# Group loops written out, and row, one-hot and quotient slots by the group's number modulo three

## What was changed

Every loop over groups is written out on every engine (`Fori` is gone), so that group numbers, slices and the values that semaphores are waited for are constants. A row slot in stages 0 and 1 is the group's number modulo three, one in stages 2 and 3 modulo five as before; one-hot and quotient slots are the number modulo three. The waits follow: a slot waits for the group three before. SyncE loads the quotients of group g + 6 where it loaded those of g + 5, between the indices of g + 5 and the store of g. Increments that only primed a counter for the loops are dropped, as is one `nop` per group of GpSimd.

```diff
 SOFT = (0, 3)
...
-READ0 = 4
-TURN0 = 3
-SLOT_BEFORE = [[(-1, 3), (-1, 4), (-1, 2), (0, 0), (0, 1)]] * 2 + [[(-1, s) for s in range(5)]] * 2
+RS = [3, 3, 5, 5]
 JB = 9
...
 
-        def hot(l, s):
+        def hot(l, g):
 
             n = NT * C[l] * P // 2
...
 
-        def row_slot(l, s):
-
-            w, i = ROWW[l], ROW_SLOT[l][s]
+        def row_slot(l, g):
+
+            w, i = ROWW[l], g % RS[l]
             space, o = rows_big, i * G * w
             if l < 2 and i == 2:
                 space, o = spare_big[:, :, :].rearrange("p a c -> p (a c)"), NK * 96 if l == 0 else 0
...
-            def store_rows(l, g, s):
+            def store_rows(l, g):
                 sp.wait_ge(scanned[l], 2 * g + 3 if l == 0 else g + 2)
-                sp.dma_start(run_store(l, g), row_slot(l, s)).then_inc(row_stored[l][s], 16)
-
-            def load_srow(l, g, s):
-
-                if not isinstance(g, int) or g >= 2:
-                    sp.wait_ge(hot_ready[l], g - 1)
-                sp.dma_start(srow16(l, s), quot_tab[bass.ds(g * G + GP[l], C[l]), :].rearrange("c e -> (c e)")
-                             .partition_broadcast(NP)).then_inc(srow_loaded[s], 16)
+                sp.dma_start(run_store(l, g), row_slot(l, g)).then_inc(row_stored[l][g % U], 16)
+
+            def load_srow(l, g):
+
+                if g >= NG:
+                    return
+                if g >= HR:
+                    sp.wait_ge(hot_ready[l], g - HR + 1)
+                sp.dma_start(srow16(l, g), quot_tab[g * G + GP[l]:(g + 1) * G, :].rearrange("c e -> (c e)")
+                             .partition_broadcast(NP)).then_inc(srow_loaded[g % U], 16)
 
...
-                    for s in range(U):
-                        load_indices(l, s, s)
+                    for g in range(U):
+                        load_indices(l, g)
                     if l == 3:
                         sp.wait_ge(ern_ready, 2)
                         store_er()
                 else:
                     sp.wait_ge(quot_stored, 16)
                 sp.wait_ge(split_ready[l], 1)
-                load_srow(l, 0, 0)
-                load_srow(l, 1, 1)
+                for g in range(HR):
+                    load_srow(l, g)
                 if l == 3:
                     load_er(2)
-                for s in range(2, U):
-                    load_srow(l, s, s)
+                for g in range(HR, U):
+                    load_srow(l, g)
                 if l == 0:
                     load_er(1)
-                with nc.sync.Fori(1, IT) as it:
-                    for s in range(U):
-                        load_indices(l, it * U + s, s)
-                        load_srow(l, it * U + s, s)
-                        store_rows(l, it * U + (s - U), s)
-                for s in range(U):
-                    store_rows(l, NG - U + s, s)
+                load_srow(l, U)
+                for g in range(NG):
+                    if g + U < NG:
+                        load_indices(l, g + U)
+                    load_srow(l, g + U + 1)
+                    store_rows(l, g)
...
                     scatter_er(1)
-                    for s in range(2, U):
-                        gather_group(0, 16, s)
                 elif l == 3:
                     scatter_er(2)
-                with nc.gpsimd.Fori(0 if l else 1, IT) as it:
-                    for s in range(U):
-                        gather_group(l, it * 16 + 16, s)
+                for g in range(0 if l else 2, NG):
+                    gather_group(l, g)
 
                 for s in range(U):
...
+            def put_mask(l, g):
+
+                if g >= U:
+                    act.wait_ge(filled[l], fills(g - U, 1))
+                nc.scalar.copy(mask[:, g % U, :, 0:C[l]], place[:, :, g, CM - C[l]:CM]).then_inc(mask_ready[l], 1)
+
+            def wait_slot(l, g):
+
+                if g >= RS[l]:
+                    act.wait_ge(row_stored[l][(g - RS[l]) % U], stores(g - RS[l]))
+                if g >= RS[l] - 1:
+                    act.wait_ge(row_read[l], g - RS[l] + 2)
...
-                def act_group(it, s):
-                    g = it * U + s
-                    if not isinstance(g, int) or g + 3 < NG:
-                        put_mask(l, g + 3, s + 3)
+                for g in range(NG):
+                    if g + 3 < NG:
+                        put_mask(l, g + 3)
                     if l in SOFT:
-                        weigh_rows(l, it, s)
+                        weigh_rows(l, g)
                     elif l == 1:
-                        multiply_rows(it, s)
-
-                with nc.scalar.Fori(0, IT - 1) as it:
-                    for s in range(U):
-                        act_group(it, s)
-                for s in range(U):
-                    act_group(IT - 1, s)
...
-                    def round_of(it, s):
-                        fetch(*later(it, s, 2), 0)
-                        turn(*later(it, s, 1))
-                        fetch(*later(it, s, 2), 1)
-                        dots(*later(it, s, 1))
-
-                    for n in range(2):
-                        fetch(0, n, 0)
-                        fetch(0, n, 1)
-                    turn(0, 0)
-                    dots(0, 0)
-                    with nc.tensor.Fori(0, IT - 1) as it:
-                        for s in range(U):
-                            round_of(it, s)
-                    for s in range(U):
-                        round_of(IT - 1, s)
+                    for g in range(2):
+                        fetch(g, 0)
+                        fetch(g, 1)
+                    turn(0)
+                    dots(0)
+                    for g in range(NG):
+                        fetch(g + 2, 0)
+                        turn(g + 1)
+                        fetch(g + 2, 1)
+                        dots(g + 1)
                 else:
-                    with nc.tensor.Fori(0, IT) as it:
-                        for s in range(U):
-                            fetch(it, s, 0)
-                            fetch(it, s, 1)
+                    for g in range(NG):
+                        fetch(g, 0)
+                        fetch(g, 1)
 
...
-            def wait_hot(l, it, s):
-
-                dve.wait_ge(srow_loaded[s], it * 16 + 16 * (IT * l + 1))
-                dve.wait_ge(fetched[l][1], it * U + s + 1)
-
...
+            def wait_hot(l, g):
+
+                dve.wait_ge(srow_loaded[g % U], loads(l, g))
+                if g >= HR:
+                    dve.wait_ge(fetched[l][1], g - HR + 1)
...
-                dve.wait_ge(fetched[l][q], g + (1 if q == 0 else 3))
+                dve.wait_ge(fetched[l][q], g + 1)
...
-            def run_groups(group, marks):
-
-                with nc.vector.Fori(0, IT - 1) as it:
-                    step.enter(it, U * marks)
-                    for s in range(U):
-                        group(it, s)
-                step.leave(IT - 1)
-                for s in range(U):
-                    group(IT - 1, s)
...
-            def multiply_first(it, s):
-
-                it, s = it + s // U, s % U
...
+            def multiply_first(g):
+
+                if g >= NG:
                     return
-                before, of = SLOT_BEFORE[1][s]
-                dve.wait_ge(row_stored[1][of], it * 16 + 16 * (before + 2))
+                s = g % U
+                if g >= RS[1]:
+                    dve.wait_ge(row_stored[1][(g - RS[1]) % U], stores(g - RS[1]))
                 dve.wait_ge(filled[1], fills(g, 1))
-                dve.wait_ge(gathered[s], it * (16 * GP[1]) + rows_in(1))
-                link(v.tensor_copy(weights_ps, gauss[:, 0:1, bass.ds(g * G, G)]))
-                link(v.tensor_tensor(row_slot(1, s)[:, :, 0:D], ring[:, s, :, :],
+                dve.wait_ge(gathered[s], rows_in(1, g))
+                link(v.tensor_copy(weights_ps, gauss[:, 0:1, g * G:(g + 1) * G]))
+                link(v.tensor_tensor(row_slot(1, g)[:, :, 0:D], ring[:, s, :, :],
                                      weights_ps.rearrange("p a j -> p j a").broadcast_to([P, G, D]), ALU.mult))
 
-            def sum_rows(it, s):
...
             def loop_rows():
 
-                def group(it, s):
-                    sum_rows(it, s)
-                    multiply_first(it, s + 1)
-
                 first_fills(1, 3)
-                multiply_first(0, 0)
-                run_groups(group, (G - 1) + 2 * (NB - 1) + 2)
+                multiply_first(0)
+                for g in range(NG):
+                    sum_rows(g)
+                    multiply_first(g + 1)
 
             def loop_max():
 
                 first_fills(2, 3)
-                run_groups(max_rows, (G - 1) + 2 * (NB - 1))
+                for g in range(NG):
+                    max_rows(g)
 
             n_exp = n_root = 0
 
```

More of the change, by code:

```diff
@@ L55 @@
 HR = 3
-FILL0 = 8
 SOFT = (0, 3)
@@ L435, in load_er @@
                 sp.dma_start(er_raw, er_edges[0:EP, :].rearrange("(p j) h -> p j h", j=J)).then_inc(er_loaded, 16)
-            for s in range(2, U):
```

(161 more changed lines are left out.)

150 lines of the change are left out of this document (56 added, 94 removed).

## The program it belongs to

```python
# layer 0: attention with two heads over the incoming edges, then a batch norm
h_edge = ((x[src] + edge_attr_64) @ W).reshape(-1, 2, 64)
s = leaky(el(h_edge) + er(x)[dst]);  alpha = segment_softmax(s, dst)
x = layernorm(x + relu(bn(segment_sum(h_edge * alpha, dst).mean(1))))
# layer 1: four weighted sums of the sources' rows
g = exp(sum(-0.5 * (edge_attr_3 - mu) ** 2 * inv_sigma ** 2))      # 4 weights per edge
x = layernorm(x + sum_k(segment_sum((x @ Wk)[src] * g[:, k], dst)) + x + bias)
# layer 2: maximum over the incoming edges
x = layernorm(x + segment_max(x[src] * norm[src] * norm[dst], dst))
# layer 3: attention with one head, with self loops
x = layernorm(x + segment_sum(segment_softmax(e, dst) * (x @ W)[src], dst) + bias)
```

## Where the time went without the edit

| | |
|---|---|
| median of 3 runs | 3576.71 us (3572.29 to 3580.84) |
| the profiled execution | 3572.6 us, span 3570.8 us |
| busy: TensorE (PE) | 2837.4 us, 79% |
| busy: VectorE (DVE) | 2461.2 us, 69% |
| busy: GpSimd (POOL) | 2297.8 us, 64% |
| busy: ScalarE (ACT) | 1369.3 us, 38% |
| mean granted TensorE clock | 0.894 |
| instructions | 71127 |

### Its profile

The page is one execution under the profiler, slowest core; times in us unless marked ns, Lnnn a source line. Parts: engine busy times, 40 slices in busy tenths (PEclk is TensorE's granted clock), DMA queues, the critical chain, the costliest instruction groups (busy, mean ns, idle before and its releaser), DMA issues.

```text
span 3570.8 us, 71127 instructions
## 1 busy us (share of the span) xinstructions
PE 2837.4 (79%) x19376; PEld 2041.1 (57%) x19376; DVE 2461.2 (69%) x8030; ACT 1369.3 (38%) x5560; POOL 2297.8 (64%) x2256
## 2 busy tenths in 40 slices
PE   1499888887458888888846899999982799999993
PEld 1377666665436555555535666666651566666663
DVE  6489787777647777777783455555564588887886
ACT  1267666556316776777771000000000133333332
POOL 6777777777356665666615666666646766666653
PEclk9899998998579999999975999999985899999995
DMA  7145444444114444444443133322321232222221
GB/s 211 32 138 158 138 141 136 136 137 130 62 41 140 167 166 166 164 161 153 156 178 79 43 80 79 77 73 79 79 77 24 55 81 79 80 74 78 80 69 39
DMA packets 169186, 377.94 MB, mean 106 GB/s; under 512 B 77699, under 2 KB 102515, under 8 KB 157238
## 3 DMA queue, kind: packets, MB, share of 16 engines
q1 hardware_dynamic: 87782, 290.46, 22.0%
q0 software_dynamic: 81104, 84.82, 13.0%
HBM read 155.32 MB, written 219.59 MB: 105 GB/s over the span
## 4 chain that ended last, share of the span: by engine, by line
PE 31%; DVE 21%; POOL 18%; issue 17%; DMA 8%; DVEq 3%; ACT 1%; SPq 1%; POOLq 0%; ACTq 0%
PE ps L785 30%; POOL ring_big L521 14%; DMA xw<-quot_tab 5%; DVE rows_big L1240 4%; DVE rows_big L1330 3%; POOL rows_big L558 3%; DVE ring_big L1097 3%; DVE rows_big L1216 2%; DVE wz L1075 2%; DVEq L83 1%; DMA rows_big<-dst_rows,bound_i 1%; POOL er_edges L532 1%; DVE ring_big L1096 1%; DMA run_tab<-rows_big 1%; DVE spare_big L1330 1%
## 5 line engine op out<-in xcount | busy, mean ns | idle before, releaser
L521 POOL DMA_INDIRECT ring_big<-x_tab,idx x1485 | 1456.4, 981 | 801.6 <-issue 427.7
L785 PE MATMUL ps<-gauss,wz 125*128 125x320 bf16 x7560 | 1071.7, 305 | 182.9 <-DVE wz L1075 143.0
L785 PEld LDWEIGHTS ps<-gauss,wz 125*128 125x128 bf16 x7560 | 748.7, 100 | 504.3 <-DVE ring_big L1097 106.8
L521 POOL DMA_INDIRECT ring_big<-in_x,idx x585 | 610.6, 1044 | 180.6 <-issue 177.7
L785 PE MATMUL ps<-er_mx,wz 125*128 125x320 bf16 x3780 | 563.8, 315 | 146.2 <-DVE wz L1075 126.1
L785 PE MATMUL ps<-spare_big,wz 125*128 125x320 bf16 x3375 | 519.6, 317 | 86.0 <-DVE wz L1075 81.4
L1216 DVE SCALAR_TENSOR_TENSOR rows_big<-rows_big,wexp 128x65 f32<-128x65 f32 x2088 | 523.0, 279 | 78.8 <-DVEq L1207 67.7
L785 PEld LDWEIGHTS ps<-er_mx,wz 125*128 125x128 bf16 x3780 | 384.9, 103 | 324.8 <-DVE ring_big L1097 103.9
L645 ACT ACTIVATE rows_big<-ring_big,gauss 128x64 f32<-128x64 f32 x1944 | 467.8, 333 | 248.4 <-DMA run_tab<-rows_big 150.2
L1097 DVE COPY_PREDICATED ring_big<-mask,ps 128x192 f32<-128x192 uint8 (+2 forms) x1440 | 551.0, 383 | 11.5
L625 ACT ACTIVATE rows_big<-ring_big,wexp 128x64 f32<-128x64 f32 x2106 | 515.1, 336 | 0.0
(11 more groups left out here) (258 smaller groups left out, 2012.0 us busy)
## 6 DMA issues: line engine op xcount, KB each, us to landing
run_tab<-rows_big SPq DMA_DIRECT2D x36, 2304.0 KB, 7.9
run_tab<-rows_big SPq DMA_DIRECT2D x36, 1188.0 KB, 4.6
xw<-quot_tab SPq DMA_DIRECT2D x135, 218.8 KB
run_tab<-rows_big SPq DMA_DIRECT2D x45, 594.0 KB, 3.0
rows_big<-in_edge_attr SPq DMA_DIRECT2D x45, 576.0 KB, 4.0
run_tab<-rows_big SPq DMA_DIRECT2D x45, 576.0 KB, 5.7
ring_big<-x_tab,idx POOLq DMA_INDIRECT x1485
run_tab<-spare_big SPq DMA_DIRECT2D x9, 2304.0 KB, 8.0
```

What stands on the lines that cost most here:

```text
L521: nc.gpsimd.indirect_dma_start(ring[:, s, j, 0:D], None, x_tab[l], bass.IndirectOffsetOnAxis(ap=idx[:, s, j:j + 1], axis=0)).then_inc(gath ...
L785: last = nc.tensor.matmul(ps[:, BANK0[l][q] + c - c0, 0:NB * D], hot(l, s)[:, a, c * P:(c + 1) * P], split(l)[:, t, a * NB:(a + 1) * NB, : ...
```

## Measured

Run time went down by 4.8%.

| | before | after |
|---|---|---|
| median | 3577.9 us (3572.3 to 3580.8) | 3407.1 us (3401.8 to 3408.9) |
| ratio to before | 1 | 0.9522, 95% interval 0.9505 to 0.9538 |
| the profiled execution's span | 3570.8 us | 3407.1 us |
| mean granted TensorE clock | 0.894 | 0.913 |
| instructions | 71127 | 58388 |

The account below looks back on a forecast made before the run. Bounds: GpSimd's gathers in stage 0, a VectorE-TensorE ring in stage 1, TensorE in stage 2; stage 3 loses time at VectorE's loop end. 10 + 64 + 35 + 37 = 146 us off 3576.7 gives about 3430 us, range 3375 to 3500.

Parts of the forecast that it names:

- only 10 us: Stage 0, bounded by GpSimd's gathers: dropping one nop per group and eight loop ends gives 10 us.
- 64 us, by the store wait and the stall at the loop's end: Stage 1: three slots in turn remove ScalarE's store wait, straight code the stall; 44 x 1.44 = 64 us.
- the 16.3 us forecast: Stage 1: a step that doesn't wait for a store, taken from code behind the loop, 16.31 us against 17.75.
- ScalarE's wait of 19.79 us: Stage 1: wait for the store of a row slot used two groups earlier, to be removed by three slots in turn.
- the ring: Stage 1, VectorE and TensorE: ten rows with their picks, then the next fetch's first four blocks; sets the 16.31 us step.
- dynamic slices and register waits: Claimed to give nothing: two rows with their pick and tile take 1.5 us in the loop and behind it.
- at most TensorE's idle time, 35 us, by the earlier quotients: Stage 2: one group more of quotient lead gives back at most TensorE's idle time, 40 us at most; 35 taken.
- a step of 14.3 us, 37 us: Stage 3: without VectorE's 5.40 us stand at the loop's end, a step falls from 15.15 to about 14.3 us: 37 us.
- The way to the other side: Written-out code fetched once per group starves TensorE: 1 us per group, gains halved, about 3640 us; chance of slower 0.04.

## Looking back

### Why the prediction was right or wrong

The forecast was 146 us less (3430 us); the median went from 3577.9 to 3407.1 us, 171 us less. The direction and the size held, but two of the terms (stages 1 and 2) came out near their size for another reason than the one given most weight, one came to nothing, and 45 us were not in the sum, so that the total came as near as it did partly by luck: the sum was 27 us too high for stage 0 and the steps (146 for 119), and the 45 us more than made up for it.

**The main cause is the end of VectorE's loop.** With only VectorE's loops written out the kernel of before got 117 us faster (ratio 0.9671), with only those of the four other engines 19 us, with all of them and nothing else of the change 107 us. In the trace of before the sequencer of VectorE stands idle behind each of the loop's 28 jumps back, for example 6.65 us in stage 1 and 2.95 + 2.40 us in stage 3, once in five groups. In stages 1 to 3 this adds up to about 105 us; with VectorE's loops written out the steps of these stages lost 113 us, so nearly all of it reached the end. Behind each of the 28 jumps VectorE went on 1.3 to 1.5 us after a packet of instructions had landed. The stall is thus a wait for the code at the start of the loop. By the Trainium skill (Runtime: NRT & Kernel Launch, "Instruction fetch mechanics") prefetch is sequential and a "taken branch whose target isn't in the current 2-page window forces a DMA fetch of the target page before execution can continue". The trace agrees with that. No run changed the length of the loop's body, and why the packet comes later in stage 1 than in the others stays open.

**Stage 0, "only 10 us": nothing came.** Its last group ends at 893.4 us after 891.0. The gathers are the bound, 299 in 400 us in both kernels; its first group starts 8 us earlier, and its 44 steps take 10.6 us more, as GpSimd issues its last gather at 888.5 us before and at 890.1 us after. The GpSimd loop ends and the nops that were to give 10 us gave none.

**Stage 1, "64 us, by the store wait and the stall at the loop's end": 62.5 us, for the most part by the second.** The step fell to the 16.3 us forecast. The forecast had taken that from two groups that it placed behind the loop; they lie inside it (1772.77 to 1789.08 us, the loop's last branch at 1803.6), where neither the stall nor a store wait fell between them. So it was the right step with the wrong place, and no comparison of looped with straight code. But with row slots and everything else as before and only the loops gone, 49 of the 62.5 us were already there; with the row slots alone put back into the changed kernel, stage 1 took 19.5 us more and the kernel 18 us. ScalarE's wait of 19.79 us looked like the larger part, but ScalarE is busy 13 us of a step of 16.3 and takes up most of such a wait itself. What failed here was to weigh a long wait of an engine that isn't in the ring above a shorter stall of one that is. That dynamic slices and register waits would give nothing held: two rows with their pick and tile take 1.50 us in the loop and 1.48 us in straight code.

**Stage 2, "at most TensorE's idle time, 35 us, by the earlier quotients": 29.4 us, and not by the quotients.** The bound by TensorE's idle time was sound, and TensorE is busy 389 of 400 us now; but the bound was worked out for 45 groups of 15.5 us, and a group took 14.6 us (642.7 over 44), which makes it 37 us and not 40. Which cause would give it back was wrong: with only the loops gone the stage had lost 23.8 us, and with the quotients loaded five groups ahead again it took 5.8 us more (14 us in the whole kernel). The wait of VectorE for quotients, 118.8 us in 400, became a wait for TensorE, 149.0 us in 400.

**Stage 3, "a step of 14.3 us, 37 us": 29.3 us.** The stall of 5.40 us at the loop's end went as forecast. The term was mis-sized by the step, which is 14.5 us on average (637.3 over 44), not 14.3. With only VectorE's loops written out the stage takes 622.7 us (14.2 a step), 14.6 less than with the change. With all loops gone and nothing else of the change it takes 629.6 us, and with the row slots, the quotient lead or the one-hot wait put back alone 637.0, 634.5 and 636.0 us, so none of these three alone costs it. Left are the one-hot and quotient slots, the order of the first loads, or two parts together, and no run tried them. Where it shows is TensorE: in 245 us of steady steps it is idle for VectorE's one-hot tiles for 8 us with the change and 1.5 us with VectorE's loops alone written out.

**Left out: the starts of stages 1 to 3, 45 us.** The forecast looked at the steady step and had no term for the one-hot slots' wait for the fetch of the group two before. In the steady step that wait is worth little: with it back the 44 steps of stages 1, 2 and 3 moved by 3.7, -0.6 and -1.3 us. At a stage's start it binds: the third set of one-hots goes into a slot that was never used, and waited 14.56 us for the first fetch. With that one wait put back the starts of stages 1 and 2 were 13 us longer each and the kernel 29 us slower. Stage 3's start gained 19.6 us, and kept 17.5 of them when that wait was put back. There the third quotients are now queued ahead of a load that waits for GpSimd's scatter, and VectorE's wait of 30.82 us for them has become one of 14.96 us for the fourth. That this order is the cause is read from the trace; it wasn't tried alone.

**The way to the other side didn't come.** Code written out was to starve TensorE. Writing out the loops of TensorE, ScalarE, GpSimd and SyncE brought 127 more packets of instructions, by their size TensorE's, and the kernel was still 19 us faster.

The parts put back one at a time cost 18 us (row slots), 14 us (quotient lead) and 29 us (one-hot wait), 61 us together; with 107 us for the loops that is 168 of the 171 us.

### What to carry to other kernels

Look at an engine's sequencer right behind the branch of its hardware loop: if it stands there and the engine is in the ring that sets the step, write out that engine's loop first, and perhaps only that one. A long wait of an engine with slack is worth what is left when its slack is used up: here 19.8 us once in five groups over nine iterations gave 18 us in all. And when slots or waits are changed, read the first groups of each stage by themselves, since a wait that is implied in the steady step can be the longest one there.

### What the runs showed of the hardware that was not expected

- Behind a jump back in VectorE's loop its sequencer stood for 2.8 to 7.5 us, with the branch itself 0.06 us, and went on 1.3 to 1.5 us after an instruction packet had landed, behind 28 of 28 jumps. The loops of TensorE, ScalarE, GpSimd and SyncE, written out, gave 19 us in all, and GpSimd's gathers in stage 0 kept their pace of 17.4 us a group.
- With VectorE's loops written out fewer instruction packets came on queue 14 (154 for 275), about half of the difference because fewer instructions were executed; with the other engines' written out more came on queue 8 (152 for 25).
- Writing out the other four engines' loops as well gave nothing measurable on top of VectorE's: 3471.0 us for all of them (0.9694 of before, 0.9674 to 0.9713), 3462.8 us for VectorE's alone (0.9671, 0.9655 to 0.9688).
